# One output bank for all projections, and the position terms of blocks 5 to 7 taken one block earlier

## The chip, the cores and the metric

The kernel runs on the 8 cores of one Trainium2 chip. Each core computes one of the 8 rows of the batch and shares nothing with the others but the weights in memory. The time is that of the slowest core, in microseconds (us) on the device, the median of several runs. Where a core is not named, a profile is that of its slowest core.

## What is computed

One layer for x of 8 x 512 x 128: a layer norm, a recurrence over time on 1024 channels (16 heads of 64) and a small feed-forward net with ternary weights that gates it.

```python
xn = layernorm(x)                       # 512 x 128 for each core
k  = exp(1j * 10 * (xn @ Wk))           # 1024 channels
v  = xn @ Wv
r  = exp(1j * t * freqs)                # rotors, position
out_pos   = real(cumsum(v * r) * conj(r)) / sqrt(t)
out_assoc = real(cumsum(v * conj(shift(k))) * k) / sqrt(t)
s  = (out_pos * g_pos + out_assoc * g_assoc) @ Wo
g  = silu(ternary(gelu(ternary(xn, w_up)), w_down))
out = x + s * g
```

`ternary` divides its input by its root mean square and uses weights of -1, 0 and 1 (the sign, where the magnitude is over half the mean magnitude).

## The kernel before

Channels lie on the 128 partitions, time along the free dimension. The 1024 channels are 8 blocks of 128 (c = 0 to 7). Time is kept in four interleaved rows (t = 4l + r), even ones (r = 0, 2) ahead of odd ones, so that a cumulative sum runs over 256 sums of two.

The program is written out by hand for five engines that meet in semaphores; each engine runs its own list strictly in the order written. PE (TensorE) multiplies, DVE (VectorE) scans and works on PSUM, ACT (ScalarE) makes sines, scaled copies and GELU, POOL (GpSimd) multiplies and adds in SBUF, SP starts the transfers. The product with float32r operands (keys, values, lags, up) is made of three products of high and low parts; products of plain float32 operands appear as two instructions each in the trace.

For each block c:

- **Association term.** PE makes `keys(c)` and `values(c)`. ACT rounds the keys, in turns, to whole turns (`whole`), DVE takes the fraction (`fraction`), ACT makes its sine and cosine (`key_trig`). DVE binds (`bind_even`, `bind_odd`), scans (`scan_assoc`) and sums (`sum_odd`); POOL multiplies with the key (`probe_assoc`, `sum_probed`); PE projects with w_o (`project_assoc`).
- **Position term.** It needs sums of the values over tiles only (`value_sums`, four at a time). ACT scales two of them (`outer_scaled`), DVE combines them (`chunk_weights`), binds them to the rotors (`bind_pos`) and scans (`scan_pos`); POOL turns them back (`turn_back`, `y_sum`); PE multiplies them with four weights made of w_o (`project_parts`), which ACT makes with `part_weights`. `POSITION_AT[c]` tells which position terms are taken in block c.

The position terms stand off by one on PE: in block c it runs `project_parts` for the terms of `POSITION_AT[c - 1]`, and `value_sums` for the first term of `POSITION_AT[c + 1]`. The feed-forward net is spread over blocks 1 to 6: magnitudes and signs of its weights in blocks 1 and 2, `ternary` on DVE and `up` on PE and `hidden` (GELU) on ACT in block 3, `h_back` (16 transposes) and `copy_h` in block 4, `squares` in blocks 4 and 5, `down` in block 5.

At the end PE adds up the output in two banks, one for even and one for odd tiles (`ps_out`): `project_lags` (terms with earlier tiles), `back` (the association part, which was gathered transposed in a bank of its own and copied out by ACT into `projT`), `spread` (the position parts, copied out into `parts`) and the last two blocks of the association term (`assoc_onto_out`). DVE multiplies each half with the gate and adds x, and SP stores it.

At the head PE runs `WARMERS` products of zeros that nothing reads, until the input is there. The weights w_k are split on ACT (`k_high`) and DVE (`k_low`) in three pieces of 128, 384 and 512 columns; those of w_v on ACT and POOL.

## Time and profile before

| | us |
|---|---|
| median of 3 runs | 82.98 (82.42 to 83.07) |
| the profiled execution | 83.27 |
| its span, first to last instruction of the slowest core (core 4) | 81.5 |
| spans of the 8 cores | 79.5 to 81.5 |
| busy on that core: PE, DVE, POOL, ACT | 66.2, 63.9, 59.2, 55.1 |

The time of an execution is 1.8 us more than its longest span. A row of the timeline is: start, length, engine, line, operation, output and inputs, shape, how many instructions, and in brackets how long the engine stood idle ahead of it and whom it waited for. A group's length is from its first start to its last end, and since matmuls are pipelined their ends overlap the next start; for PE the distance between starts tells the rate.

### The profile page before, as it was taken

To read this page: it belongs to the slowest core of one execution; us is meant where nothing else is said; L and a number is where in the kernel's file an instruction comes from. 1 tells how busy PE (TensorE), PEld (TensorE's weight loads), DVE (VectorE), ACT (ScalarE), POOL (GpSimd) and SP (SyncE) were. 2 spreads that over 40 slices of the span, in tenths; PEclk is the share of its full clock that TensorE was granted. 3 is DMA by queue.
4 is the path that set the end of the run, shared out by engine and by line. 5 is a ranking of instruction groups with operands and counts; after the bars stand their busy time and mean duration, and the time that the engine had idled before them with its cause. 6 is when DMAs were issued, how large, how long until landed. Compare 5 with 4: busy or idle time off the path is not lost.

```text
span 81.5 us, 1165 instructions; the slowest of 8 cores (79.5 to 81.5 us)
## 1 busy us (share of the span) xinstructions
PE 66.2 (81%) x321; PEld 47.5 (58%) x321; DVE 63.9 (78%) x142; ACT 55.1 (68%) x137; POOL 59.2 (73%) x66
## 2 busy tenths in 40 slices
PE   3999889489995990899472998979868999999920
PEld 1333467247661760748421884759727987999910
DVE  2299088899999989997998899895929799993160
ACT  4314279479994799993892449998899997690000
POOL 6748345996999789979926999899489789990000
PEclk9999999999999999957999579999999999999999
DMA  1368999400000000000000000000000000000003
GB/s 17 120 115 277 225 230 300 140 0 0 0 4 0 0 0 4 8 0 0 0 0 0 0 0 4 0 0 0 0 0 8 0 4 0 0 0 0 0 26 103
DMA packets 4166, 3.23 MB, mean 40 GB/s; under 512 B 320, under 2 KB 3392, under 8 KB 4160
## 3 DMA queue, kind: packets, MB, share of 16 engines
q1 hardware_dynamic: 4016, 3.15, 14.7%
q8 instruction: 2, 0.03, 0.2%
q14 instruction: 4, 0.03, 0.1%
q10 hardware_dynamic: 144, 0.02, 0.1%
HBM read 2.90 MB, written 0.26 MB: 39 GB/s over the span
## 4 chain that ended last, share of the span: by engine, by line
PE 41%; DVE 30%; ACT 16%; issue 8%; DVEq 1%; ACTq 0%
PE psum L673 10%; PE psum L682 10%; PE psum L703 8%; DVE assoc L368 4%; DVE turn_r L321 4%; DVE psum L361 4%; PE psum L709 3%; ACT w_part L563 3%; ACT h L579 3%; DVE assoc L353 3%; DVE assoc L372 3%; PE psum L768 2%; PE psum L762 2%; PE psum L727 2%; ACT outer L556 2%
## 5 line engine op out<-in xcount | busy, mean ns | idle before, releaser
L262 POOL TENSOR_TENSOR assoc<-assoc,trig 128x1024 f32<-128x1024 f32 x7 | 16.6, 2372 | 6.1 <-DVE assoc L372 6.1
L703 PEld LDWEIGHTS psum<-y,w_part 128*128 128x128 f32 x64 | 10.0, 227 | 3.5 <-issue 2.5
L250 POOL TENSOR_TENSOR turned<-pos_s,rot 128x512 f32<-128x512 f32 x8 | 10.7, 1336 | 0.9 <-DVE pos_s L347 0.8
L703 PE MATMUL psum<-y,w_part 128*128 128x128 f32 x64 | 10.0, 311 | 0.6 <-ACT w_part L563 0.6
L368 DVE TENSOR_TENSOR_SCAN assoc<-psum,assoc 128x255 f32<-128x255 f32 x16 | 10.1, 670 | 0.0
L563 ACT ACTIVATE w_part<-wo,coef 128x128 f32<-128x128 f32 x32 | 10.1, 395 | 0.0
L268 POOL TENSOR_TENSOR assoc<-assoc 128x512 f32<-128x512 f32 x7 | 9.4, 1336 | 0.5
L673 PE MATMUL psum<-warm_pe 128*128 128x512 bf16 x24 | 8.2, 521 | 1.2 <-DVE warm_pe L426 1.2
L331 DVE SCALAR_TENSOR_TENSOR psum<-psum,rot,outer 128x128 f32<-128x128 f32 x16 | 4.9, 354 | 3.2 <-ACT outer L556 2.2
L682 PE MATMUL psum<-xpd_hi,wv_hi 128*128 128x512 f32 x8 | 4.6, 575 | 3.5 <-DVE psum L331 3.1
L682 PE MATMUL psum<-xnT_hi,wv_hi 128*128 128x512 f32 x8 | 3.8, 479 | 4.3 <-DVE psum L361 4.2
L709 PE MATMUL psum<-assoc,wo 128*128 128x512 f32 x12 | 7.0, 670 | 0.0
L556 ACT ACTIVATE outer<-psum,rot 128x128 f32<-128x128 f32 x16 | 4.9, 363 | 2.6 <-PE psum L682 2.6
L321 DVE SCALAR_TENSOR_TENSOR turn_r<-turn_m,psum 128x512 f32<-128x512 f32 x8 | 5.4, 678 | 1.3 <-ACT turn_m L540 1.3
L673 PEld LDWEIGHTS psum<-warm_pe 128*128 128x128 bf16 x24 | 3.0, 128 | 5.9 <-issue 3.8
L361 DVE SCALAR_TENSOR_TENSOR psum<-psum,par,trig 128x512 f32<-128x512 f32 x8 | 6.0, 753 | 0.4
L353 DVE SCALAR_TENSOR_TENSOR assoc<-psum,par,trig 128x510 f32<-128x510 f32 x8 | 5.9, 740 | 0.5 <-ACT trig L550 0.5
L243 POOL TENSOR_TENSOR w_lag<-wo,coef 128x1536 f32<-128x1536 f32 x2 | 5.5, 2766 | 1.0 <-DVE coef L399 1.0
L540 ACT ACTIVATE turn_m<-psum 128x512 f32<-128x512 f32 x8 | 4.7, 583 | 2.1 <-PE psum L682 2.1
L372 DVE TENSOR_TENSOR assoc<-psum,assoc 128x512 f32<-128x512 f32 x8 | 5.5, 690 | 0.2
L716 PE MATMUL psum<-w_lag,wvt 128*128 128x384 f32 x16 | 5.5, 485 | 0.0
L547 ACT ACTIVATE trig<-turn_r 128x512 f32<-128x512 f32 x7 | 4.4, 624 | 1.4 <-DVE turn_r L321 1.4
(134 smaller groups left out, 172.0 us busy)
## 6 DMA issues: line engine op xcount, KB each, us to landing
wk_in<-w_k_dram SPq DMA_DIRECT2D x2, 256.0 KB, 6.0
wv_in<-w_v_dram SPq DMA_DIRECT2D x2, 256.0 KB, 5.5
wo<-w_o_dram SPq DMA_DIRECT2D x1, 512.0 KB, 7.1
wvt<-w_v_t_dram SPq DMA_DIRECT2D x1, 512.0 KB, 8.3
xt<-x_dram SPq DMA_DIRECT2D x1, 256.0 KB, 2.8
wu_in<-w_up_t_dram SPq DMA_DIRECT2D x1, 256.0 KB, 7.0
wd_in<-w_down_t_dram SPq DMA_DIRECT2D x1, 256.0 KB, 7.3
out_dram<-res SPq DMA_DIRECT2D x2, 128.0 KB, 2.3
```

Source lines behind the costliest of these rows:

```text
L250: nc.gpsimd.tensor_tensor(turned[:, :, :, :], pos_s[:, c % 2, :, :].unsqueeze(2).broadcast_to((P, 2, 2, NL)), chunk_rotors(c).unsqueeze(1) ...
L262: nc.gpsimd.tensor_tensor(rows, rows, trig[:, c % NT, :, :], ALU.mult).then_inc(s_aprobe, 1)
L268: nc.gpsimd.tensor_tensor(rows[:, COS, :], rows[:, COS, :], rows[:, SIN, :], ALU.add).then_inc(s_asummed, 1)
L321: nc.vector.scalar_tensor_tensor(turn_r[:, c % 2, :], turn_m[:, c % 2, :], ROUND, ps_k, ALU.subtract, ALU.subtract).then_inc(s_r, 1)
L353: nc.vector.scalar_tensor_tensor(assoc[:, c % NP, :, EVEN, 1:L], ps_v[:, 1:L].unsqueeze(1).broadcast_to((P, 2, L - 1)), gate_assoc[:, c:c ...
L361: nc.vector.scalar_tensor_tensor(ps_assoc, ps_v[:, L:T].unsqueeze(1).broadcast_to((P, 2, L)), gate_assoc[:, c:c + 1], trig[:, c % NT, :, 0 ...
L368: nc.vector.tensor_tensor_scan(row, ps_assoc[:, j, 0:L - 1], row, 0.0, ALU.add, ALU.add).then_inc(s_ascan, 1)
L563: nc.scalar.mul(w_part[:, c, n, :], wo[:, c, :], coef[:, c, n:n + 1]).then_inc(s_wpart, 1)
L673: nc.tensor.matmul(ps_k, warm_pe[:, 0:P], warm_pe[:, :], start=True, stop=True)
L682: last = nc.tensor.matmul(out, w[w_part][:, c * P:(c + 1) * P], data[x_part][:, :], start=(n == 0), stop=(n == 2))
L703: last = nc.tensor.matmul(ps_parts[:, n * NL:(n + 1) * NL], w_part[:, c, n, :], y[:, c % NY, n // 2, :], start=(c == 0 and n == 0), stop=( ...
L709: nc.tensor.matmul(ps_proj, wo[:, c, :], assoc[:, c % NP, COS, :, :].rearrange("p e l -> p (e l)"), start=(c == 0), stop=(c == CB - 3), sk ...
```

## The change

- **Warmers.** 16 instead of 24.
- **Keys.** w_k is no longer scaled by `TURNS` when it is split. ACT's `whole` multiplies by it while it rounds into integers (`turn_n`), and DVE's `fraction` multiplies and subtracts in one operation. `k_low` goes from DVE to POOL: its first piece between two steps of `input_rms`, its second behind them, its third behind block 0's work, and `v_low(2)` from block 0 to block 1.
- **One output bank.** `ps_total` holds 4 tiles x 128 columns. `project_summed` writes each block's association term straight to it, with the term as the stationary operand (four products of 128 columns instead of one of 512). `back`, `projT` and its copy are gone. `project_parts` swaps its operands: two products of 256 columns instead of four of 128. `project_lags` has nine products instead of fifteen, and stands in block 5 ahead of `down` instead of behind block 6. DVE waits once, for the whole output.
- **Position terms.** `POSITION_AT` is `((0,), (1,), (2,), (3, 4), (5, 6), (7,), (), ())` instead of `((0,), (1,), (2,), (3, 4), (5,), (6, 7), (), ())`.
- **Order of work.** ACT makes `part_weights(3)` and `(4)` together in block 2, and in block 3 `outer_scaled(4)` stands behind the first two `hidden` instead of ahead of them, `outer_scaled(5)` behind the third. PE runs `up(0)` and `up(1)` ahead of the projections in block 3, `up(2)` and `up(3)` around the value sums, the product for the threshold ahead of the projections in block 2, and `project_parts` ahead of the value sums of a block's second term.

```diff
-WARMERS = 24
+WARMERS = 16
...
-POSITION_AT = ((0,), (1,), (2,), (3, 4), (5,), (6, 7), (), ())
+POSITION_AT = ((0,), (1,), (2,), (3, 4), (5, 6), (7,), (), ())
...
         def _(pool):
+            def k_low(n):
+                pool.wait_ge(s_wkhi, n + 1)
+                nc.gpsimd.tensor_tensor(piece(wk[1], n), piece(wk_in, n), piece(wk[0], n).bitcast(F32), ALU.subtract).then_inc(s_wklo, 1)
+
             def v_low(n):
...
                 nc.gpsimd.tensor_tensor(rms, rms, rms_eps, ALU.add).then_inc(s_q, 1)
+                k_low(0)
                 pool.wait_ge(s_q, 3)
...
             input_rms()
+            k_low(1)
             v_low(0)
...
                 if c == 0:
+                    k_low(2)
+                if c == 1:
                     v_low(2)
...
             def fraction(c):
-                dve.wait_ge(s_m, c + 1)
+                dve.wait_ge(s_n, c + 1)
                 need(dve, s_trig, c - 1)
-                nc.vector.scalar_tensor_tensor(turn_r[:, c % 2, :], turn_m[:, c % 2, :], ROUND, ps_k,
-                                               ALU.subtract, ALU.subtract).then_inc(s_r, 1)
+                nc.vector.scalar_tensor_tensor(turn_r[:, c % 2, :], ps_k, TURNS, turn_n[:, c % 2, :],
+                                               ALU.mult, ALU.subtract).then_inc(s_r, 1)
...
             dve.wait_ge(s_gate, R)
+            dve.wait_ge(s_out, 1)
             for e in (EVEN, ODD):
-                dve.wait_ge(s_out, e + 1)
...
                 dve.wait_ge(s_res, e + 1)
...
                 need(act, s_r, c - 1)
-                nc.scalar.activation(turn_m[:, c % 2, :], ps_k, ACT.Identity, bias=ROUND).then_inc(s_m, 1)
+                nc.scalar.mul(turn_n[:, c % 2, :], ps_k, TURNS).then_inc(s_n, 1)
...
                 for p in POSITION_AT[c][1:]:
-                    outer_scaled(p)
+                    if c != 3:
+                        outer_scaled(p)
                 if c == 1:
...
                 if c == 2:
+                    part_weights(3)
+                    part_weights(4)
                     rotor_abs(2)
...
                     hidden(1)
+                    outer_scaled(POSITION_AT[3][1])
+                    hidden(2)
                     outer_scaled(POSITION_AT[4][0])
-                    hidden(2)
                     hidden(3)
...
                     outer_scaled(POSITION_AT[c + 1][0])
-                if c + 1 < CB:
+                if c + 1 in (1, 2, 5, 6, 7):
                     part_weights(c + 1)
...
                     nc.scalar.activation(h_rms[:, 2, :], h_rms[:, 1, :], ACT.Identity, bias=RMS_EPS).then_inc(s_heps, 1)
-                    act.wait_ge(s_passoc, CB - 2)
-                    nc.scalar.copy(projT[:, :], ps_proj).then_inc(s_projT, 1)
                     act.wait_ge(s_parts, CB)
-                    nc.scalar.copy(parts[:, :, :].rearrange("p a l -> p (a l)"), ps_parts).then_inc(s_copied, 1)
+                    nc.scalar.copy(parts[:, :, :].rearrange("p n m -> p (n m)"), ps_parts).then_inc(s_copied, 1)
             silu()
...
             def project_parts(c):
+
                 pe.wait_ge(s_y, 2 * (c + 1))
                 pe.wait_ge(s_wpart, 4 * (c + 1))
-                for n in range(4):
-                    last = nc.tensor.matmul(ps_parts[:, n * NL:(n + 1) * NL], w_part[:, c, n, :], y[:, c % NY, n // 2, :],
-                                            start=(c == 0 and n == 0), stop=(c == CB - 1), skip_group_check=True)
+                for side in range(2):
+                    last = nc.tensor.matmul(ps_parts[:, side * 2 * DM:(side + 1) * 2 * DM], y[:, c % NY, side, :], w_part[:, c, 2 * side:2 * side + 2, :].rearrange("p n m -> p (n m)"),
+                                            start=(c == 0 and side == 0), stop=(c == CB - 1), skip_group_check=True)
                 last.then_inc(s_parts, 1)
...
-            def project_assoc(c):
+            def project_assoc(c, e, rows, terms):
+
+                for a in range(2):
+                    for j in range(terms):
+                        last_product = nc.tensor.matmul(ps_out[:, 2 * a + e, :], rows[:, j, :].rearrange("p (l a) -> p a l", a=2)[:, a, :], wo[:, c, :],
+                                                        start=(c == 0 and e == EVEN and a == 0), stop=(c == CB - 1 and j == SIN), skip_group_check=True)
+                return last_product
+
+            def project_summed(c):
                 pe.wait_ge(s_asummed, c + 1)
-                nc.tensor.matmul(ps_proj, wo[:, c, :], assoc[:, c % NP, COS, :, :].rearrange("p e l -> p (e l)"),
-                                 start=(c == 0), stop=(c == CB - 3), skip_group_check=True).then_inc(s_passoc, 1)
+                for e in (EVEN, ODD):
+                    last_product = project_assoc(c, e, assoc[:, c % NP, :, e, :], 1)
+                last_product.then_inc(s_passoc, 1)
...
                 pe.wait_ge(s_laglo, 1)
-                pe.wait_ge(s_r, CB)
-                pe.wait_ge(s_hT, R)
-                for e, later, tiles, lags in ((EVEN, 3, slice(0, 2), slice(0, 3, 2)), (EVEN, 2, slice(0, 1), slice(1, 2)), (EVEN, 1, slice(0, 1), slice(2, 3)),
-                                              (ODD, 3, slice(0, 1), slice(1, 2)), (ODD, 2, slice(0, 1), slice(2, 3))):
+                for later in range(1, R):
                     for w_side, x_side in ((0, 0), (0, 1), (1, 0)):
-                        nc.tensor.matmul(ps_out[e][:, tiles, :], of_time(xnT[x_side], later), lag[w_side][:, lags, :],
-                                         start=(later == 3 and w_side == x_side), stop=False, skip_group_check=True)
+                        nc.tensor.matmul(ps_out[:, 0:later, :], of_time(xnT[x_side], later), lag[w_side][:, 3 - later:3, :],
+                                         start=False, stop=False, skip_group_check=True)
...
                 if 0 < c < CB - 1:
-                    project_assoc(c - 1)
-                for p in POSITION_AT[c][1:]:
-                    value_sums(p)
+                    project_summed(c - 1)
+                if c == 2:
+                    pe.wait_ge(s_wabs, 2)
+                    nc.tensor.matmul(ps_ff[1][:, 0:2], ones[:, :], wabs[:, :], start=True, stop=True).then_inc(s_wsum, 1)
+                if c == 3:
+                    up(0)
+                    up(1)
                 if c:
...
                         project_parts(p)
+                for p in POSITION_AT[c][1:]:
+                    value_sums(p)
+                if c == 3:
+                    up(2)
                 if c + 1 < CB and POSITION_AT[c + 1]:
...
                     lag_products(1).then_inc(s_lag, 1)
-                if c == 2:
-                    pe.wait_ge(s_wabs, 2)
-                    nc.tensor.matmul(ps_ff[1][:, 0:2], ones[:, :], wabs[:, :], start=True, stop=True).then_inc(s_wsum, 1)
                 if c == 3:
-                    for r in range(R):
-                        up(r)
+                    up(3)
                 if c == 4:
...
                 if c == 5:
+                    project_lags()
                     down()
-                if c == 6:
-                    project_lags()
-            pe.wait_ge(s_projT, 1)
-            for r in range(R):
-                back(r)
             pe.wait_ge(s_copied, 1)
...
                 spread(r)
-            pe.wait_ge(s_asummed, CB - 1)
-            for e in (EVEN, ODD):
-                assoc_onto_out(CB - 2, e, assoc[:, (CB - 2) % NP, :, e, :], 1)
             pe.wait_ge(s_last, 1)
-            assoc_onto_out(CB - 1, EVEN, last, 2).then_inc(s_out, 1)
+            project_assoc(CB - 1, EVEN, last, 2)
+            project_summed(CB - 2)
             pe.wait_ge(s_last, 2)
-            assoc_onto_out(CB - 1, ODD, assoc[:, (CB - 1) % NP, :, ODD, :], 2).then_inc(s_out, 1)
+            project_assoc(CB - 1, ODD, assoc[:, (CB - 1) % NP, :, ODD, :], 2).then_inc(s_out, 1)
```

On PE, from `values(6)` in block 5 to the end: of before first. L682 is `values`, L709 and L712 the association term, L703 and L704 `project_parts`, L727 and L734 `project_lags`, L752 and L759 `down`. Before:

```order
L682 MATMUL psum<-xpd_lo,wv_hi 128x512
L682 MATMUL psum<-xpd_hi,wv_lo 128x512
L703 MATMUL psum<-y,w_part 128x128 x4
L752 MATMUL psum<-wd,hT 128x128 x16
L682 MATMUL psum<-xnT_hi,wv_hi 128x512
L682 MATMUL psum<-xnT_lo,wv_hi 128x512
L682 MATMUL psum<-xnT_hi,wv_lo 128x512
L709 MATMUL psum<-assoc,wo 128x512
L703 MATMUL psum<-y,w_part 128x128 x8
```

The same place after (of the nine products of the lags the last two are shown):

```order
L712 MATMUL psum<-wo,assoc 128x128 x4
L704 MATMUL psum<-w_part,y 128x256 x4
...
L734 MATMUL psum<-lag_hi,xnT_lo 128x384
L734 MATMUL psum<-lag_lo,xnT_hi 128x384
L759 MATMUL psum<-wd,hT 128x128 x16
L682 MATMUL psum<-xnT_hi,wv_hi 128x512
L682 MATMUL psum<-xnT_lo,wv_hi 128x512
L682 MATMUL psum<-xnT_hi,wv_lo 128x512
L712 MATMUL psum<-wo,assoc 128x128 x4
L704 MATMUL psum<-w_part,y 128x256 x2
```

The parts of block 6 stood behind `down` and `values(7)`, together with those of block 7; now they stand ahead of the lags, `down` and `values(7)`, together with those of block 5.

On ACT, blocks 4 and 5 of the changed kernel. L554 is `outer_scaled`, L586 `copy_h`, L582 `squares`, L561 `part_weights`, L545 to L548 `key_trig`:

```order
L554 ACTIVATE outer<-psum,rot 128x128 x2
L586 COPY hT<-psum 128x4x128 x4
L582 ACTIVATE h_sq,h_sum<-h 128x512
L554 ACTIVATE outer<-psum,rot 128x128 x2
L561 ACTIVATE w_part<-wo,coef 128x128 x4
L545 ACTIVATE trig<-turn_r 128x512
L546 ACTIVATE trig<-turn_r 128x512
L548 ACTIVATE trig<-trig 128x512
L582 ACTIVATE h_sq,h_sum<-h 128x512 x3
L657 ACTIVATE h_rms<-h_sum 128x4
L561 ACTIVATE w_part<-wo,coef 128x128 x8
```

The first row is new (the pair of block 6, ahead of `copy_h`), and the pair that stood between `key_trig` and the three squares is gone. The last row, the weights of blocks 6 and 7, has its place behind the squares, as before.

On POOL, block 0 and the start of block 1. L264 and L270 are `probe_assoc` and `sum_probed`, L252 to L259 the position term, L237 is `k_low`:

```order
L264 TENSOR_TENSOR assoc<-assoc,trig 128x1024
L270 TENSOR_TENSOR assoc<-assoc 128x512
L252 TENSOR_TENSOR turned<-pos_s,rot 128x512
L258 TENSOR_TENSOR y<-turned 128x128
L259 TENSOR_TENSOR y<-turned 128x128
L237 TENSOR_TENSOR wk_lo<-wk_in,wk_hi 128x512
L264 TENSOR_TENSOR assoc<-assoc,trig 128x1024
```

The low part of w_k for blocks 4 to 7 is new here, in the place that the low part of w_v had.

## Rows read from the trace of the kernel before

**Rows 1.** Page, busy by engine, and one group: busy, mean ns.
```profile
PE 66.2 (81%) x321; PEld 47.5 (58%) x321; DVE 63.9 (78%) x142; ACT 55.1 (68%) x137; POOL 59.2 (73%) x66
...
L250 POOL TENSOR_TENSOR turned<-pos_s,rot 128x512 f32<-128x512 f32 x8 | 10.7, 1336 | 0.9 <-DVE pos_s L347 0.8
```

**Rows 2.** Chain that ended last: start, length, engine, output, line; its end.
```profile
67.00 0.96 PE psum L682 x3
...
68.81 1.78 PE psum L703 x16
70.60 1.73 PE psum L727 x15
72.33 0.99 PE psum L756 x8
...
75.11 1.90 PE psum L768 x16
...
77.11 0.43 DVE res L507
```

**Rows 3.** Timeline of all engines, 1 to 10 us: the head.
```profile
1.24 8.18 PE L673 MATMUL psum<-warm_pe 128*128 128x512 bf16 x24 [1.24 <-DVE warm_pe L426]
...
6.24 1.11 DVE L447 TENSOR_SCALAR xn<-xt,mean_var,small 128x128 f32<-128x128 f32 x4
...
7.09 1.83 PEld L673 LDWEIGHTS psum<-warm_pe 128*128 128x128 bf16 x9 [0.18 <-issue]
...
9.25 0.60 PE L785 MATMUL psum<-signed,xn 128*128 128x128 f32 x4
```

**Rows 4.** Timelines of DVE, POOL and PE, 23 to 28 us: w_k's low part.
```profile
23.08 1.62 DVE L376 SCALAR_TENSOR_TENSOR wk_lo<-wk_in,wk_hi 128x512 fp32r<-128x512 f32 x1
24.62 1.01 DVE L413 TENSOR_TENSOR rot_r<-psum,rot_n 128x384 f32<-128x384 f32 x2
...
24.10 1.73 POOL L250 TENSOR_TENSOR turned<-pos_s,rot 128x512 f32<-128x512 f32 x1
...
26.73 1.30 POOL L239 TENSOR_TENSOR wv_lo<-wv_in,wv_hi 128x512 fp32r<-128x512 f32 x1
...
27.61 0.40 PE L682 MATMUL psum<-xnT_hi,wk_lo 128*128 128x512 f32 x1
```

**Rows 5.** Timelines of ACT and DVE, 32 to 40 us: block 2.
```profile
32.30 1.28 ACT L563 ACTIVATE w_part<-wo,coef 128x128 f32<-128x128 f32 x4
33.47 0.63 ACT L547 ACTIVATE trig<-turn_r 128x512 f32<-128x512 f32 x1
...
36.75 0.60 ACT L575 ACTIVATE psum<-wu_in 128x512 f32<-128x512 f32 x1
...
38.77 0.16 DVE L385 TENSOR_SCALAR wthr<-psum 128x2 f32<-128x2 f32 x1 [0.58 <-PE psum L818]
38.94 0.76 DVE L361 SCALAR_TENSOR_TENSOR psum<-psum,par,trig 128x512 f32<-128x512 f32 x1
```

**Rows 6.** Timelines of DVE, PE and ACT, 48 to 69 us: blocks 4 and 5.
```profile
48.83 0.76 DVE L361 SCALAR_TENSOR_TENSOR psum<-psum,par,trig 128x512 f32<-128x512 f32 x1
...
52.28 0.62 DVE L331 SCALAR_TENSOR_TENSOR psum<-psum,rot,outer 128x128 f32<-128x128 f32 x2 [0.20 <-DVE assoc L372]
...
54.84 1.13 PE L703 MATMUL psum<-y,w_part 128*128 128x128 f32 x8 [0.58 <-ACT w_part L563]
...
56.51 1.04 PE L745 MATMUL psum<-signed,h 128*128 128x128 f32 x8
...
63.15 3.74 PE L752 MATMUL psum<-wd,hT 128*128 128x128 f32 x32
...
66.31 2.43 ACT L563 ACTIVATE w_part<-wo,coef 128x128 f32<-128x128 f32 x8
```

**Rows 7.** Waits by engine, line, releaser: us in total, times, longest.
```profile
DVE psum L331 <- ACT outer L556: 2.2, 3, 1.4
```

**Rows 8.** PE by stretches: stretch, length, busy, instructions, granted clock, DMA share.
```profile
42.00:44.30 2.30, 0.27 (x1) 1.00 0.00 0
44.40:47.90 3.50, 3.50 (x12) 0.52 0.00 0
```

More of the change, by code:

```diff
@@ L149, in build @@
         last = sb("last", [P, 2, L])
-        projT = sb("projT", [P, T])
-        parts = sb("parts", [P, 4, NL])
+        parts = sb("parts", [P, 4, DM])
         res = sb("res", [P, R, DM])
@@ L155, in build @@
         bank = [psum[:, i, :] for i in range(8)]
[L156 removed]
+        ps_k, ps_v, ps_pd, ps_share, ps_total, ps_parts = bank[0:6]
         ps_ff = bank[6:8]
@@ L231, in _ @@
                 sp.wait_ge(s_fin, e + 1)
-                sp.dma_start(out_t[:, e, :, :], parity(res, e)).then_inc(s_store, 16)
+                sp.dma_start(out_t[:, e, :, :], parity(res[:, :, :], e)).then_inc(s_store, 16)
             sp.wait_ge(s_store, 32)
@@ L530, in k_high @@
                 act.wait_ge(s_wk[n // 2], 16)
-                nc.scalar.activation(piece(wk[0], n), piece(wk_in, n), ACT.Copy, scale=TURNS).then_inc(s_wkhi, 1)
+                nc.scalar.copy(piece(wk[0], n), piece(wk_in, n)).then_inc(s_wkhi, 1)
             def v_high(n):
@@ L753, in down @@
                 last.then_inc(s_down, 1)
-            def back(r):
-                nc.tensor.matmul(ps_out[r % 2][:, r // 2, :], of_time(projT[:, :], r), ident, start=False, stop=False, skip_group_check=True)
             def spread(r):
@@ L761, in spread @@
                 for part, sign_ in ((far, ident), (2 + far, ident if r > 1 else neg_ident)):
-                    nc.tensor.matmul(ps_out[r % 2][:, r // 2, :], parts[:, part, :], sign_, start=False, stop=False, skip_group_check=True)
-            def assoc_onto_out(c, e, rows, terms):
-                for a in range(2):
-                    for j in range(terms):
-                        last_product = nc.tensor.matmul(ps_out[e][:, a, :], rows[:, j, :].rearrange("p (l a) -> p a l", a=2)[:, a, :], wo[:, c, :],
-                                                        start=False, stop=(j == SIN), skip_group_check=True)
-                return last_product
+                    nc.tensor.matmul(ps_out[:, r, :], sign_, parts[:, part, :], start=False, stop=False, skip_group_check=True)
             def sums_of_tiles(a):
```

27 lines of the change are left out of this document (9 added, 18 removed).

## The prediction, made before the changed kernel was run

> **What bounds the kernel now.** The execution taken apart has a span of 81.5 us on its slowest core and a time of 83.27 us. The page's first part shows no engine that is full: PE is the busiest with 81% of the span [rows 1]. So the order in which engines wait for each other matters more than any sum. The chain that ended last says where: PE warmers at the head, then mostly DVE through blocks 0 to 3, ACT through blocks 4 and 5, and PE alone from 67.00 to 77 us [rows 2]. I read that chain first, then the timeline of each engine around its changes of hand, then the waits, and last the granted clock by stretches.
>
> **Head: 24 warmers become 16.** The last nine weight loads of the warmers begin at 7.09 and span 1.83 us, so they stand (1.83 - 0.10)/8 = 0.216 us apart (2.4 GHz); the fifteen ahead of them, from 1.24 on, stand 0.4 apart (1.2 GHz). The four xn tiles are ready at 6.24 + 1.11 = 7.35, yet the transposes start at 9.25, straight behind the warmers [rows 3]. Eight fewer warmers are 8 x 0.216 = 1.7 us; they then end at about 7.5, just behind xn, so all of it counts. The bound from below is 0, if an input or the clock takes the place of the warmers (rival C).
>
> **Rounding and the low parts of w_k.** The rounding step keeps its shapes on ACT and DVE (a multiplication into integers for an addition): 0, hidden by nothing and needing nothing. The low parts leave DVE for POOL. The 512-column one holds DVE from 23.08 to 24.62, where the next instruction starts: 1.5 us on the chain [rows 4]. POOL pays 1.30 us (its 512-column subtraction for w_v) and gets back about 0.45, since its `turned` took 1.73 us beside DVE's subtraction and about 1.28 elsewhere [rows 1, 4]. Its own price is between 1.30 and, if a DVE operation slows it as it did `turned`, 1.8; I take 1.30, the same operation on the same shape. The Trainium skill (GPSIMD Engine Reference, 4.1 Engine selection) says of an elementwise operation with two inputs that it belongs on VectorE, GpSimd being about twice as slow. By that page the move would cost POOL twice what it frees on DVE; by the rows it costs 1.30 and frees 1.5, as DVE's own was slow beside POOL.
> What it costs: POOL's y of block 0 ends near 24.6, so w_k's low part is ready near 25.9, while PE reaches the third product of keys(4) near 24.7 (27.61 less the 2.9 that lag products and bind_odd(1) come earlier) [rows 4]. Behind it on PE stand the projections of block 0 and the value sums of block 2; on ACT the rounding of block 4 and everything after it waits for the key. So ACT moves forward by only 2.2 us, DVE by 3.2.
>
> **Block 2.** ACT ends w_part(2) at 33.47 before, 31.3 after. From there to sign(0) it took 36.75 - 33.47 = 3.3 us, and now w_part(3) and w_part(4) stand in between: 2 x 1.17 (33.47 less 32.30) = 2.3. sign(0) ends at 31.3 + 3.3 + 2.3 + 0.6 = 37.5 [rows 5]. DVE loses its wait of 0.58 us for the threshold, whose product now stands ahead of the projections on PE: bind_odd(3) goes from 38.94 to about 35.1 [rows 5]. Its ternary(0) comes at 36.4 and waits 1.1 us for sign(0). That gives back what was won: DVE is 2.7 ahead behind it. Block 3 goes on with the same sequence on either engine, with up(0) and up(1) earlier: bind_odd(4) at 45.9 instead of 48.83 [rows 6].
>
> **Block 4, two position terms.** DVE took 3.45 us from bind_odd(4) to the weights of block 5 (48.83 to 52.28) [rows 6]: they come at 49.3, those of block 6 after bind_even and the scans of block 5 at 52.1. ACT is not late any more: in block 3 its GELU table load no longer stands behind outer_scaled(4), for which it waited, and w_part(4) is out of the way. But PE has value_sums(7) ahead of the transposes of h, and that waits for the weights of block 6: 52.65. The transposes start at 53.4 instead of 56.51 [rows 6], 3.1 us earlier. DVE's waits for ACT for `outer`, 2.2 us in three, go [rows 7].
>
> **Block 5, the term that decides.** PE now takes project_parts(6) here, ahead of the lags, of down and of values(7). It needs w_part(6), and ACT still makes that behind the squares of block 5. ACT's list from the first transpose to w_part(6) was 66.31 + 2.43/2 - 56.51 = 11.0 us; one pair of `outer` (0.5) leaves it: 53.4 + 10.5 = 63.9 us [rows 6]. PE has done values(6), the projection of block 4 and parts(5) by 59.65, so it stands 4.3 us. The same kind of wait, for block 4, cost 0.58 us before, at 54.84 [rows 6]. Queued behind it: parts(6) 0.9; lags, nine products at 0.12 to 0.16 (fifteen took 1.73) 1.1 [rows 2]; down 3.7 [rows 6]; then values(7), for which DVE's bind_odd(7) waits. values(7) starts at 63.9 + 5.8 = 69.7, against 67.00: 2.7 later.
>
> **Tail.** From values(7) to the first `res` took 77.11 - 67.00 = 10.1 us. Removed: one block's parts 0.9, the lags 1.73, the way back 0.99. Added: the even half waits for the odd one, 0.95 (half of 1.90), and PE, no longer filling the time with lags, waits for ACT's copy of the parts, 0.9; the projections in 128-column pieces are 0.1 dearer at most [rows 2]. That is 10.1 - 3.6 + 1.9 = 8.4. Net: +2.7 - 1.7 = +1.1 us, before the clock.
>
> **The clock.** PE's granted clock fell twice, each time right behind a stretch with little work: 42.00 to 44.30 had 0.27 us of it, then 44.40 to 47.90 stood at 0.52 (1.2 GHz) [rows 8]. The wait forecast here is twice as long as any in the record. So I expect it to leave PE at 1.2 GHz when parts(6), the lags and down arrive. For a low stretch of the length seen (3.5 us) half the rate costs at most 3.5/2 = 1.75 us, of which I take 1.6, as small products lose a little less; at the head 1.2 GHz lasted 5.85 us, from 1.24 to 7.09, which bounds the loss at 2.7 [rows 3]. A second low stretch is likely around 46 us, where PE again has little to do; it would push value_sums(6) behind DVE by up to 1.6 us, and before had its own share; I take 0.5. The Trainium skill (TensorE: Matmul & The Clock Gate, HAM oscillation) describes the same sequence, bursts that each start at half clock after a wait; the trace agrees with 0.52.
>
> **Sum.** 83.27 + 1.1 + 1.6 + 0.5 = 86.5 us against this execution; the median of the three runs, 82.98, lies 0.3 lower, which gives 86.2.
>
> **The rivals.**
> A. *The wait without the clock.* PE keeps 2.4 GHz through a wait of 4.3 us; nothing in the record is as long, and the shorter ones were followed by a fall. 82.98 + 1.1 = 84.1.
> B. *Faster: w_part(6) is there in time.* The place is ACT between the first transpose of h and project_parts(6); for no wait it must be there at 59.65, 4.3 us earlier than I find, and at about 62.8 the sum without clock loss turns to no change. Then values(7) starts at 59.65 + 5.8 = 65.4 and the tail is 1.7 shorter: 82.98 - 1.6 - 1.7 = 79.7. For it speaks that DVE waited 2.2 us for `outer` [rows 7], so ACT was late there and everything behind moves with it; against it that the 10.5 us behind the transposes are ACT's own busy work.
> C. *The head or POOL gives less.* Few warmers leave PE at 1.2 GHz for the keys (5.8 us at half speed at most, most of it behind DVE and ACT: 1.2 us), or POOL's extra 1.3 us comes through whole at keys(4). Then 87.5.
> D. *Nothing to be seen.* The wait is 3 us instead of 4.3 and the clock takes little: within 82.15 to 83.8.
>
> **How the numbers follow.** Forecast 0.56, A 0.14, C 0.10, B 0.10, D 0.10. One per cent is 0.83 us, about what a measurement can tell from none. Slower by over 1% are the forecast, A (1.3% above, with half its own error below the limit: 0.10 of 0.14) and C: 0.76. Same: D and the rest of A, 0.14. Faster: B, 0.10. The range leaves out B's faster end and a case with the full 2.7 us of clock and C together: from 83.2 (a wait of 3.4 us, no clock loss) to 88.2 (1.1 + 2.7 + 1.6 above 82.98, cut by 0.2). The likeliest case alone spans 85.0 to 87.5.
>
> **What would show it.** In the profile after: first transposes near 7.5 us; the 512-column low part of w_k on POOL near 24.6 and a wait of PE and ACT for it; DVE's ternary waiting for ACT's sign; the h transposes near 53.4; a wait of PE `psum<-w_part,y` for ACT's w_part of about 4 us near 60 to 64, with the granted clock near 0.5 behind it; values(7) near 71, and then no wait of DVE before the last scans, but one of 4 to 5 us before `res`. The forecast is wrong if that wait is under 3 us, or if DVE's block 4 ends more than 2 us away from 54.

## The result and the profile after

| | before | after |
|---|---|---|
| median, us (4 runs each, on one chip) | 82.92 (82.42 to 83.07) | 88.89 (88.82 to 89.06) |
| ratio | | 1.073, 95% interval 1.069 to 1.078 |
| slowest span; the execution's time | 81.5; 83.27 | 87.3 (core 5); 89.06 |
| spans of the 8 cores | 79.5 to 81.5 | 85.1 to 87.3 |

In some executions the cores of one die run at a lower granted clock and take longer; medians are over all executions, ratios over the others alone. The changed kernel is 6.0 us slower; forecast were 3.2 us, and 88.89 lies 0.7 us above the range. The page after, its first part and the clock's row (the span in 40 slices of 2.2 us, in tenths of full speed); it answers to [rows 1]:

```profile
PE 66.4 (76%) x303; PEld 49.5 (57%) x303; DVE 61.7 (71%) x139; ACT 54.7 (63%) x136; POOL 60.3 (69%) x69
...
PEclk9999999859999999957998589999975569999995
```

PE, DVE, ACT and POOL are busy for as long as before, within 2.2 us each, in a span that is 5.8 us longer: what came is waiting and a lower clock. The clock's row has four dips: near 18, 38 and 50 us, and the longest near 67, at three quarters of the span. The end of the chain after, beside [rows 2] (start, length, engine, output, line):

```profile
64.83 0.73 ACT h_sq L582 x2
65.79 1.18 ACT w_part L561 x4
67.10 2.05 PE psum L704 x4
69.15 2.24 PE psum L734 x9
71.39 3.57 PE psum L759 x32
74.97 0.69 PE psum L682 x3
```

ACT's squares and w_part lead into PE's parts of block 6, the lags (L734), down (L759) and values(7) (L682). PE's own timeline there, with the waits in brackets, answers to [rows 6]:

```profile
56.42 1.04 PE L752 MATMUL psum<-signed,h 128*128 128x128 f32 x8
...
61.90 1.10 PE L704 MATMUL psum<-w_part,y 128*128 128x256 f32 x4 [1.43 <-ACT w_part L561]
67.10 2.05 PE L704 MATMUL psum<-w_part,y 128*128 128x256 f32 x4 [4.10 <-ACT w_part L561]
...
74.72 0.47 PE L682 MATMUL psum<-xnT_hi,wv_hi 128*128 128x512 f32 x1
```

The same four products took 1.10 us at 61.90 and 2.05 behind the wait of 4.10. Two stretches of PE, of the view by stretches (stretch, length, then busy time of PE, PEld, DVE, ACT and POOL with the number of instructions, granted clock, DMA share, GB/s):

```profile
62.90:67.10 4.20, 0.10 (x1) 0.03 (x1) 3.20 (x6) 3.98 (x13) 4.12 (x5) 0.68 0.00 0
67.10:71.20 4.10, 4.10 (x14) 3.74 (x15) 0.00 (x0) 1.12 (x5) 3.79 (x3) 0.50 0.01 4
```

PE has 0.10 us of work in 4.2, and then works at 0.50 of the clock (1.2 GHz) for 4.1 us. The waits after (engine and what waited, releaser: total, times, longest) show who paid:

```profile
DVE assoc L359 <- PE psum L682: 9.4, 1, 9.4
...
PE psum L704 <- ACT w_part L561: 5.5, 2, 4.1
```

DVE stood 9.4 us for values(7), although it had long been ready. The head after, beside [rows 3] (ACT's row waits for a transfer):

```profile
1.24 6.17 PE L673 MATMUL psum<-warm_pe 128*128 128x512 bf16 x16 [1.24 <-DVE warm_pe L427]
...
6.57 1.12 DVE L448 TENSOR_SCALAR xn<-xt,mean_var,small 128x128 f32<-128x128 f32 x4
...
7.25 0.82 PE L781 MATMUL psum<-signed,xn 128*128 128x128 f32 x4
...
7.76 0.30 ACT L529 CAST wk_hi<-wk_in 128x128 fp32r<-128x128 f32 x1 [0.67 <-DMA wk_in<-w_k_dram]
```

So the transposes start 2.0 us earlier than in [rows 3]. The clock's first dip, on PE of the slowest core, by stretch and by product:

```profile
16.60:20.60 4.00, 4.00 (x11) 2.94 (x10) 3.82 (x9) 4.00 (x12) 3.20 (x2) 0.57 0.01 2
...
16.89 0.63 PE L682 MATMUL psum<-xnT_hi,wv_hi 128*128 128x512 f32 x1
...
26.75 0.39 PE L682 MATMUL psum<-xnT_hi,wk_lo 128*128 128x512 f32 x1
```

The products from 16.89 on stand 0.43 us apart, where such products stand 0.23 apart at the full clock. The last row is the third product of keys(4). On core 3, which kept the full clock there, it came earlier and had waited for POOL (as on cores 0, 2, 6 and 7):

```profile
26.23 0.50 PE L682 MATMUL psum<-xnT_hi,wk_lo 128*128 128x512 f32 x1 [1.07 <-POOL wk_lo L237]
```

DVE in block 2 to 4, beside [rows 5] and [rows 6]:

```profile
29.42 0.56 DVE L382 TENSOR_TENSOR lag_lo<-psum,lag_hi 128x384 fp32r<-128x384 f32 x1 [0.51 <-ACT lag_hi L565]
...
38.49 0.75 DVE L392 SCALAR_TENSOR_TENSOR wu<-h,wthr,psum 128x512 fp32r<-128x512 f32 x1 [0.98 <-ACT psum L573]
...
47.00 0.76 DVE L367 SCALAR_TENSOR_TENSOR psum<-psum,par,trig 128x512 f32<-128x512 f32 x1
...
54.94 0.62 DVE L337 SCALAR_TENSOR_TENSOR psum<-psum,rot,outer 128x128 f32<-128x128 f32 x2 [1.79 <-ACT outer L554]
```

bind_odd(4) (47.00) is 1.8 us earlier than before. But DVE then waits 1.79 us for `outer` of block 6, and the transposes of h start at 56.42 against 56.51: by there the whole gain of blocks 0 to 4 is gone. PE shows why (the dip at 38 us held nobody up: no engine waits for PE between 37 and 42 us):

```profile
47.82 0.80 PE L682 MATMUL psum<-xnT_hi,wv_hi 128*128 128x512 f32 x1 [0.89 <-DVE psum L367]
...
50.54 1.22 PE L712 MATMUL psum<-wo,assoc 128*128 128x128 f32 x8
...
53.14 0.58 PE L682 MATMUL psum<-xpd_hi,wv_hi 128*128 128x512 f32 x1
```

```profile
47.82:50.54 2.72, 2.72 (x6) 2.15 (x7) 2.48 (x5) 2.71 (x5) 2.18 (x4) 0.50 0.01 3
```

The six products from 47.82 on (values(5), keys(7)) took 2.7 us up to 50.54, at 0.50 of the clock, and value_sums(6), on which `outer` waits, came at 53.14. The cores of this one execution show what that costs. From bind_odd(4) to the transposes of h cores 2, 3 and 7, at 1.00 from 46 to 52 us, took 8.1 us; cores 0 and 6, where the low clock began earlier, 8.7; cores 1, 4 and 5 took 9.4 to 9.5.

### The profile page after: what moved, and what is told of

It is laid out like the page before. It is cut to its first block, busy times and chain, and to the rows that moved or that the text cites. A ratio compares the mean times of both kernels' runs of the same rounds, so it can differ in the third digit from the quotient of the medians.

```text
span 87.3 us, 1127 instructions; the slowest of 8 cores (85.1 to 87.3 us)
## 1 busy us (share of the span) xinstructions
PE 66.4 (76%) x303; PEld 49.5 (57%) x303; DVE 61.7 (71%) x139; ACT 54.7 (63%) x136; POOL 60.3 (69%) x69
## 4 chain that ended last, share of the span: by engine, by line
PE 40%; ACT 25%; DVE 16%; DMA 10%; issue 6%; SPq 0%; DVEq 0%; ACTq 0%
PE psum L682 13%; ACT w_part L561 7%; PE psum L726 6%; DMA wv_in<-w_v_dram 6%; PE psum L712 5%; PE psum L704 5%; PE psum L759 4%; DMA xt<-x_dram 4%; ACT h_sq L582 3%; PE psum L734 3%; PE psum L766 2%; ACT trig L548 2%; ACT outer L554 2%; ACT turn_n L538 2%; DVE psum L337 2%
## 5 line engine op out<-in xcount | busy, mean ns | idle before, releaser
L264 POOL TENSOR_TENSOR assoc<-assoc,trig 128x1024 f32<-128x1024 f32 x7 | 16.6, 2370 | 4.5 <-DVE assoc L378 4.5
L704 PE MATMUL psum<-w_part,y 128*128 128x256 f32 x32 | 9.2, 420 | 5.5 <-ACT w_part L561 5.5
L252 POOL TENSOR_TENSOR turned<-pos_s,rot 128x512 f32<-128x512 f32 x8 | 10.2, 1279 | 1.2 <-DVE pos_s L353 0.7
L561 ACT ACTIVATE w_part<-wo,coef 128x128 f32<-128x128 f32 x32 | 10.0, 396 | 0.0
L704 PEld LDWEIGHTS psum<-w_part,y 128*128 128x128 f32 x32 | 6.1, 207 | 6.8 <-POOL y L259 4.5
L712 PEld LDWEIGHTS psum<-wo,assoc 128*128 128x128 f32 x64 | 9.4, 212 | 0.7
L270 POOL TENSOR_TENSOR assoc<-assoc 128x512 f32<-128x512 f32 x7 | 8.9, 1275 | 0.6
L712 PE MATMUL psum<-wo,assoc 128*128 128x128 f32 x64 | 9.2, 292 | 0.0
L554 ACT ACTIVATE outer<-psum,rot 128x128 f32<-128x128 f32 x16 | 5.0, 365 | 4.8 <-PE psum L682 4.8
L682 PE MATMUL psum<-xnT_hi,wv_hi 128*128 128x512 f32 x8 | 4.8, 601 | 3.9 <-DVE psum L367 3.9
L673 PE MATMUL psum<-warm_pe 128*128 128x512 bf16 x16 | 6.2, 572 | 1.2 <-DVE warm_pe L427 1.2
L682 PE MATMUL psum<-xpd_hi,wv_hi 128*128 128x512 f32 x8 | 4.4, 552 | 3.0 <-DVE psum L337 2.6
L666 ACT COPY parts<-psum 128x512 f32<-128x512 f32 x1 | 0.6, 586 | 9.3 <-PE psum L704 9.3
L327 DVE SCALAR_TENSOR_TENSOR turn_r<-psum,turn_n 128x512 f32<-128x512 f32 x8 | 5.5, 682 | 1.1 <-ACT turn_n L538 1.1
L538 ACT ACTIVATE turn_n<-psum 128x512 int32<-128x512 f32 x8 | 4.7, 591 | 2.3 <-PE psum L682 2.3
L682 PE MATMUL psum<-xnT_hi,wk_hi 128*128 128x512 f32 x8 | 4.2, 521 | 2.0 <-DVE turn_r L327 1.4
```

Of the source, the lines that this page charges most:

```text
L252: nc.gpsimd.tensor_tensor(turned[:, :, :, :], pos_s[:, c % 2, :, :].unsqueeze(2).broadcast_to((P, 2, 2, NL)), chunk_rotors(c).unsqueeze(1) ...
L264: nc.gpsimd.tensor_tensor(rows, rows, trig[:, c % NT, :, :], ALU.mult).then_inc(s_aprobe, 1)
L270: nc.gpsimd.tensor_tensor(rows[:, COS, :], rows[:, COS, :], rows[:, SIN, :], ALU.add).then_inc(s_asummed, 1)
L538: nc.scalar.mul(turn_n[:, c % 2, :], ps_k, TURNS).then_inc(s_n, 1)
L554: nc.scalar.mul(outer[:, c % 2, j, :], ps_sums[:, 1, j, :], phase_of(c, row, 1)).then_inc(s_outer, 1)
L561: nc.scalar.mul(w_part[:, c, n, :], wo[:, c, :], coef[:, c, n:n + 1]).then_inc(s_wpart, 1)
```

## The experiments

Each kernel is compared with the kernel before on its own chip (83.0, 83.1 and 83.2 us in the three groups). "Position terms back" means `POSITION_AT` of before in the changed kernel.

**1. Position terms back.**

```diff
-POSITION_AT = ((0,), (1,), (2,), (3, 4), (5, 6), (7,), (), ())
+POSITION_AT = ((0,), (1,), (2,), (3, 4), (5,), (6, 7), (), ())
```

> The changed kernel with the positions of before: block 5 taken in block 4, blocks 6 and 7 both in block 5; all else stays changed. Theory W: the parts of block 6 stand behind down and values(7) again, so their late weights hold nobody; two parts (0.9 us more) come back into the tail; values(7) near 66 us; 80.5 to 82.5 us, below the kernel before. Rival T (one bank and POOL's low parts are the loss): 84 us or more, since they are all still there.

Measured: 80.63 us (79.73 to 80.85), ratio 0.969 (0.960 to 0.979). On its slowest core values(7) starts at 65.40 and the first `res` at 74.67; after, at 74.72 and 83.11. The table of positions alone makes the change slower: it costs 8.3 us, and everything else in the change gains 2.4. Of the 9.3 us by which values(7) is late, 2.9 are there at the transposes of h (53.56 to 56.42), 6.5 come behind them; the tail gives back 0.9.

**2. The weights of blocks 5 and 6 early.** ACT makes them in block 4 right behind `whole(7)`.

```diff
+                if c == 4:
+                    part_weights(5)
+                    part_weights(6)
...
-                if c + 1 in (1, 2, 5, 6, 7):
+                if c + 1 in (1, 2, 7):
```

> The changed kernel with one edit: ACT makes the projection weights of blocks 5 and 6 at the start of block 4's other work (behind the rounding of block 7), where it stood idle for 2.85 us ahead of the scaled sums of block 6, instead of behind block 4 and behind the squares of block 5. Theory W (PE's wait of 4.10 us for the weights of block 6, and the low clock behind it, are the loss): no wait of PE for them, parts(6) near 60 to 61 us instead of 67.10, values(7) near 67 instead of 74.7, granted clock 1.0 through the lags and down; 88.9 - 7.7 = 81.2 us, between 80.5 and 82.5. Rival T (the single output bank, whose even half now waits for the odd one, and the shift of work to POOL cost more than they bring, whatever PE waits for): still over 84.5 us.

Measured: 82.92 us (81.20 to 84.56), ratio 0.983 (0.973 to 0.994). The ratio rests on two of the five executions, 81.20 and 81.72; by them the weights' place costs about 7.4 us, near the 7.7 expected. The timeline (of the execution of 82.92) has no wait for w_part behind block 4. But PE's wait in block 4, 1.42 us in the changed kernel, is longer:

```profile
56.01 0.79 PE L685 MATMUL psum<-xpd_hi,wv_hi 128*128 128x512 f32 x1 [2.64 <-DVE psum L337]
```

The eight weight copies (2.3 us of ACT, from 52.30) now stand ahead of `outer` of block 6, which follows at 54.64, and PE waits for what DVE makes of it. On the four cores whose clock did not fall there, the way from bind_odd(4) to the transposes was 8.7 us, against 8.1 on such cores of the changed kernel.

**3. Zero products in PE's long wait.** 16 products of zeros into the parts' bank (values unchanged) ahead of the parts of block 6.

```diff
                     for p in POSITION_AT[c - 1]:
+                        if p == 6:
+                            for _ in range(16):
+                                nc.tensor.matmul(ps_parts, warm_pe[:, 0:P], warm_pe[:, :], start=False, stop=False, skip_group_check=True)
                         project_parts(p)
```

> The changed kernel with 16 products of zeros added by PE into the parts' bank between the parts of block 5 and those of block 6, where PE otherwise stands idle (16 x 0.216 = 3.5 us of the 4.10); they change no value. It takes the idle time away and leaves the wait for the weights. Theory W with the clock as a separate term: parts(6) starts at the same time, 67.1 us, but parts(6), lags and down run at 2.4 GHz: 5.8 us to values(7) instead of 7.6, so 88.9 - 1.8 = 87.1 us, and the granted clock is 1.0 from 66 to 72 us. If the clock does not follow idle time: 88.9. If the low clock were the whole of the loss: 83 to 84.

Measured: 86.88 us (86.78 to 90.57), ratio 1.048 (1.040 to 1.056): 2.0 us less. PE's timeline and the two stretches:

```profile
62.63 3.62 PE L813 MATMUL psum<-warm_pe 128*128 128x512 bf16 x16
66.90 1.10 PE L704 MATMUL psum<-w_part,y 128*128 128x256 f32 x4 [0.66 <-ACT w_part L561]
...
72.57 0.48 PE L682 MATMUL psum<-xnT_hi,wv_hi 128*128 128x512 f32 x1
```

```profile
62.60:66.90 4.30, 3.65 (x17) 1.50 (x16) 3.29 (x6) 4.08 (x13) 4.14 (x6) 1.00 0.00 0
66.90:72.50 5.60, 5.60 (x44) 5.50 (x45) 0.00 (x0) 1.12 (x5) 3.85 (x3) 1.00 0.01 3
```

The parts start no earlier, but from them to values(7) it takes 5.67 us and not 7.62. The lower clock is a cost of its own on top of the wait: 1.95 us. By cores, the way from the transposes of h to values(7) is 16.4 us on all eight here and 17.9 to 19.4 in the changed kernel, so the clock costs 1.5 to 3.0 us there.

**4. Block 3 filled too.** Experiment 3, and five zero products behind `up(2)`, three behind `up(3)`.

```diff
                 if c == 3:
                     up(2)
+                    for _ in range(5):
+                        nc.tensor.matmul(ps_parts, warm_pe[:, 0:P], warm_pe[:, :], start=False, stop=False, skip_group_check=True)
...
                 if c == 3:
                     up(3)
+                    for _ in range(3):
+                        nc.tensor.matmul(ps_parts, warm_pe[:, 0:P], warm_pe[:, :], start=False, stop=False, skip_group_check=True)
```

> The kernel of e3 (the changed kernel with 16 products of zeros in PE's wait of block 5), with 8 more products of zeros in block 3, 5 behind up(2) and 3 behind up(3), where PE waits 1.21 and 0.9 us. Theory K (the low clock from about 47 to 51 us follows those idle stretches, and by it PE's value sums of block 6, ACT's scaling and DVE's weights of block 6 come late): granted clock 1.0 from 46 to 52, values(5) and keys(7) take 1.4 us instead of 2.7, DVE's wait of 1.8 us for ACT in block 4 falls to about 0.5, and 86.9 - 1.3 = 85.6 us. Rival: those engines are late by themselves and the clock costs nothing there: 86.9 as e3.

Measured: 85.62 us (85.49 to 86.22), ratio 1.031 (1.027 to 1.036): another 1.3. PE and DVE in its block 4:

```profile
47.69 0.50 PE L682 MATMUL psum<-xnT_hi,wv_hi 128*128 128x512 f32 x1 [0.21 <-DVE psum L367]
...
49.18 1.09 PE L712 MATMUL psum<-wo,assoc 128*128 128x128 f32 x8
...
53.44 0.62 DVE L337 SCALAR_TENSOR_TENSOR psum<-psum,rot,outer 128x128 f32<-128x128 f32 x2 [0.42 <-ACT outer L554]
```

values(5) and keys(7) take 1.5 us where they took 2.7, and DVE's wait for `outer` is 0.42 where it was 1.79. From bind_odd(4) (46.88) to the transposes of h (54.92) it is 8.0 us, after it was 9.4. Together the two fills take 3.3 us off: that much of the changed kernel's time is the low clock in these two places (the kernel before has a low stretch of its own, [rows 8]).

**5. Only PE's order.** The changed kernel, with the parts of block 6 behind values(7).

```diff
                 if c:
-                    for p in POSITION_AT[c - 1]:
+                    for p in ((), (0,), (1,), (2,), (3, 4), (5,), (6, 7), ())[c]:
                         project_parts(p)
```

> The changed kernel with one move on PE alone: the parts of block 6 go behind values(7), together with those of block 7, as they stood before; position terms, weights and all other engines are as in the changed kernel. Theory (what costs is that the lags, down and values(7) are queued behind the waiting parts): lags 1.1 and down 3.7 start at 63.0 behind parts(5), values(7) at 67.8 instead of 74.7, tail as with the positions of before, 9.3 instead of 8.4: 88.9 - 6.9 + 0.9 = 82.9 us. Rival (what costs is that the work of block 6 is made early and delays DVE and ACT in blocks 4 and 5, however PE is ordered): 86 to 88.

Measured: 82.44 us (81.81 to 83.09), ratio 0.992 (0.989 to 0.996).

```profile
61.55 1.10 PE L704 MATMUL psum<-w_part,y 128*128 128x256 f32 x4 [1.43 <-ACT w_part L561]
...
63.73 3.74 PE L759 MATMUL psum<-wd,hT 128*128 128x128 f32 x32
67.22 0.48 PE L682 MATMUL psum<-xnT_hi,wv_hi 128*128 128x512 f32 x1
```

Nothing on ACT, DVE or POOL was moved, and 6.45 of the 8.3 us are gone. What remains against experiment 1 is 1.8 us. It is there at the transposes of h (56.07 and 53.56), so it lies in block 4, which has the second position term here.

**6. Only the table, in the kernel before.** The edit of experiment 1, reversed, in the kernel before.

> The kernel before with nothing but the new positions (blocks 5 and 6 in block 4, block 7 in block 5): 24 warmers, two output banks, low parts of w_k on DVE, lags behind block 6. Theory W: the same wait, as ACT makes the weights of block 6 behind the squares there too, near 67 us; then parts(6) 0.9 (1.6 at the low clock), down 3.7 (5.3), values(7) near 73 to 74 instead of 67.0, one block's parts less in the tail: 87 to 89 us. Rival P (taking a position term earlier only moves DVE's work and costs nothing by itself): 82.5 to 84 us.

Measured: 92.65 us (91.79 to 92.75), 9.6 more than the 83.0 of its group: far above what was expected. Only one of the six executions, 92.51, would count for a ratio, so none is given. PE in blocks 4 and 5:

```profile
57.22 0.68 PE L682 MATMUL psum<-xpd_hi,wv_hi 128*128 128x512 f32 x1 [2.02 <-DVE psum L331]
...
58.55 3.24 PE L745 MATMUL psum<-signed,h 128*128 128x128 f32 x16
...
70.05 2.05 PE L703 MATMUL psum<-y,w_part 128*128 128x128 f32 x8 [4.07 <-ACT w_part L563]
71.89 4.96 PE L752 MATMUL psum<-wd,hT 128*128 128x128 f32 x32
```

The wait for w_part(6) is the same, 4.07 us. But it ends at 70.05, where the expectation had it end near 67 as in the changed kernel. The transposes come at 58.55, 2.0 us later than in [rows 6]; the sixteen span 3.24 us, before 2.42; w_part(6) is there 11.5 us behind their start instead of 10.7; and down, at the low clock, takes 5.0 us instead of 3.7. The cores divide the first part: on cores 0 to 3 and 7 the clock did not fall at 56 to 61 us, and bind_odd(4) to the transposes took 9.7 us, against 7.7 before. ACT works without a wait in that stretch (49.45 to 56.45), as w_part(4) is still made here, ahead of `outer` of block 6. On cores 4 to 6 the fall adds 0.5 ahead of the transposes' start and 0.5 behind it. So the table costs 8.3 us in the new kernel and about 9.6 in the old one, where ACT's list is fuller.

**7. The same with zero products.** Experiment 6 and the 16 products of experiment 3.

> The kernel before with the position terms taken early (92.65 us), plus 16 zero products ahead of the parts of block 6, which start while PE waits 4.07 us for their weights. In its profile the parts, down and the third of values(7)'s products behind that wait took from 70.05 to 76.60, 6.55 us, where they would take about 4.6 at the full clock. Theory: the clock behind the wait costs 2 us there too, so 90.7; the rest of the +9.7 us over the kernel before stands ahead of the wait. Rival: the +9.7 is mostly clock (more falls than the one filled here), then filling shifts it less than 0.5: 92.2 to 92.7.

Measured: 90.45 us (89.97 to 90.64), ratio 1.088 (1.079 to 1.097): 2.2 less, near the 2.0 of experiment 3. So most of the 9.6 us stands ahead of the wait or is the wait.

**8. Part of the early weights.** Position terms back, and w_part(5) alone behind `whole(7)`, where ACT otherwise stood for 3.6 us.

> The kernel of e2 (the changed kernel with the positions of before), with ACT making the weights of block 5 in block 4's idle time, behind the rounding of block 7. Theory W (PE is the bound behind block 5, and it still waited 1.43 us for these weights at 59.05): the wait goes, everything behind comes about 1.2 us earlier, as squares and key_trig on ACT do too: 80.6 - 1.2 = 79.4 us. Rival: DVE's scans of block 7 or ACT's list set the end, then 80.3 to 80.9, no change.

Measured: 79.35 us (79.28 to 79.46), ratio 0.954 (0.952 to 0.956), as expected. Its cores run the same program and differ in their clock (span, mean granted clock):

```profile
core 1: 76.5 us, clock 0.961
core 2: 77.7 us, clock 0.956
core 3: 76.0 us, clock 1.000
```

Where the clock falls matters more than how much: on core 1 it fell at 14 to 21 us, and values(7) came 0.3 us later than on core 0; on core 2 it fell at 36 to 40 us, without a delay at bind_odd(4), and at 46 to 52, and values(7) came 1.6 us later.

**9. The same with block 3 filled.**

> The version with the positions of before and the weights of block 5 early (79.35 us), plus zero products into the accumulating bank in block 3: five behind up(2), three behind up(3), values unchanged. In its profile the cores whose granted clock was 1.000 throughout had spans of 76.0 to 76.2 us, the others, at 0.956 to 0.973, 76.5 to 77.7. Theory: the fall of the clock behind the idle stretch near 46 us is what divides them, so with the stretch filled all cores are of the first kind: slowest span about 76.3, time 77.9 us (-1.4). Rival: the divided cores differ by something else (their inputs' arrival); then 79.3, or 79.6 to 80 if the zero products also hold up PE.

Measured: 78.54 us (78.33 to 78.81), ratio 0.947 (0.940 to 0.955). All eight spans lie between 76.1 and 76.6 us. The gain is 0.8 us where 1.4 were expected: cores 1, 2, 4 and 6 still had 0.969 to 0.978, from falls at 14 to 21 us (1 and 6) and at 36 to 40 us (2 and 4). It is the fastest version here, 10.4 us below the changed kernel and 4.7 below the one before in its group.

**10. 24 warmers again.** Experiment 1 with `WARMERS = 24`.

> The kernel of e2 with 24 warmers instead of 16. If each of the eight costs what it takes, 8 x 0.216 = 1.7 us: 82.3. If the other waits of the head (the transfer of w_v, DVE's operation beside POOL) would have held it anyway, less: 81.2 to 82. If the fewer warmers had brought a low clock later on that 24 avoid: 80.6 or less.

Measured: 81.11 us (81.00 to 83.58), ratio 0.975 (0.972 to 0.977): +0.5, not +1.7. At bind_odd(4) its slowest core is 1.95 us behind that of experiment 1 (48.31 and 46.36), at the transposes of h only 0.42 (53.98 and 53.56), and it stays so. Between them the other core lost its lead to the clock. The stretch here:

```profile
48.00:50.00 2.00, 1.11 (x6) 0.75 (x5) 1.87 (x4) 1.98 (x4) 1.44 (x4) 1.00 0.00 0
```

And in experiment 1, where PE has more to do in it and goes at half the clock:

```profile
48.00:50.00 2.00, 2.00 (x7) 1.57 (x6) 1.76 (x4) 1.99 (x5) 1.92 (x4) 0.50 0.01 4
```

The runs on record go further than these two cores. From bind_odd(4) to the transposes of h a core at full clock takes 5.7 us in either kernel; such cores reach the transposes at 52.23 (core 3 of experiment 1) and 53.93 us (core 5 here), so the eight warmers do cost their 1.7 us. But with 16 warmers the slowest core is another one: in four of the five executions of experiment 1 it has a clock of 0.951 or 0.952 and a span of 78.8 to 79.1 us, while the cores above 0.96 end by 78.1; the fifth has no such core and took 79.73 us. In the three shortest executions here the slowest cores have 0.996, 0.997 and 0.965, and 79.3 or 79.4. At 14 to 21 us, too, the clock fell on 1 to 3 of the 8 cores in the profile of each of the nine kernels with 16 warmers, and on no core of the four with 24. Experiments 1 and 10 differ in the warmers alone (3 cores and none), with one profile each; all thirteen profiles say the same, so fewer warmers are the likely reason.

**11. The 512-column low part of w_k back on DVE.** Experiment 1 with `k_low(2)` on DVE, ahead of `rotor_r(1)`, and `v_low(2)` in POOL's block 0.

> The kernel of e2 with the 512-column low part of w_k on DVE again, at its old place behind block 0's scans, instead of on POOL. By the rows of before it holds DVE 1.5 us beside POOL; POOL gets 1.3 us back. Theory: DVE is 1.5 us later in block 1, but ACT, which waits for keys(4), less; the chain goes by ACT through block 2, so the end comes 0.5 to 1.2 us later: 81.1 to 81.8 us. Rival (POOL's 1.3 us are what is late): 80.0 or less.

Measured: 81.80 us (81.67 to 82.53), ratio 0.989 (0.984 to 0.995): 1.2 us more than experiment 1 by the medians, 1.6 by the ratios. Its timeline of DVE and POOL:

```profile
22.31 1.60 DVE L380 SCALAR_TENSOR_TENSOR wk_lo<-wk_in,wk_hi 128x512 fp32r<-128x512 f32 x1
...
23.32 1.73 POOL L252 TENSOR_TENSOR turned<-pos_s,rot 128x512 f32<-128x512 f32 x1
```

And in the changed kernel, where it stands on POOL:

```profile
22.86 1.28 POOL L252 TENSOR_TENSOR turned<-pos_s,rot 128x512 f32<-128x512 f32 x1
...
25.05 1.29 POOL L237 TENSOR_TENSOR wk_lo<-wk_in,wk_hi 128x512 fp32r<-128x512 f32 x1
```

On POOL both operations take 1.3; with one on each engine, overlapping, 1.6 and 1.7. The Trainium skill (SBUF — State Buffer, SBUF: two separate sides) says that DVE and GpSimd have a pair of ports in common, and that a DVE operation with two SBUF inputs and a GpSimd operation that reads SBUF shut each other out. The trace agrees, with 1.73 against 1.28 us.

## Why the prediction came out as it did

The mechanism behind block 4 was right and its largest term nearly exact; the time was 2.6 us too low against this execution (86.5 and 89.06), since block 4 was sized 1.4 us too small and the blocks ahead of it came 1.1 us late. By its own steps:

- **Head.** Forecast: transposes near 7.5. They came at 7.25, right behind the warmers; xn was ready 0.3 us later than before. Hit. But bind_odd(0) was 1.24 us earlier (15.85 and 17.09) and not 1.7: ACT waited 0.52 us for the transfer of w_v and 0.46 for an operation of DVE that took 1.05 us beside POOL instead of 0.71 (L425, at 11.42).
- **Low part of w_k.** Forecast: 1.30 on POOL, 1.5 off DVE, POOL's `turned` back at 1.28. Measured: 1.29 and 1.28, and 1.2 to 1.6 us more when it is undone. Hit in size and sign. The wait of keys(4) for POOL is there too, 1.07 us on core 3, where 1.2 were forecast. On the slowest core the low clock from 16.6 us on took its place: PE came to that product at 26.75 without a wait, 0.5 us behind core 3. The page named in the prediction (the Trainium skill, GPSIMD Engine Reference, 4.1 Engine selection) would keep the operation on VectorE; the run decides for POOL here.
- **Block 2.** Forecast: the threshold's wait gone, ternary waits 1.1 us for the sign, bind_odd(4) at 45.9. Measured: 0.98 and 47.00. The wait is a hit, so it is ACT that sets the pace, and ACT was 0.9 us late: sign(0) ended at 38.39 where 37.5 was forecast. About 0.5 of this is the head, and 0.3 the low clock (0.57) at 16.6 to 20.6 us, which the forecast did not have (bind_odd(4) at 46.59 on core 3 and 47.00 here, of which 0.1 was there at bind_odd(0)). The remaining 0.3 were not traced. DVE's own wait of 0.51 us for `lag_hi` cost nothing, since DVE waited for ACT's sign behind it.
- **Block 4.** Forecast: weights of block 6 on DVE at 52.1, transposes of h at 53.4, with 0.5 us in the sum for a second low stretch. Measured: 54.94 and 56.42. **This is the step that failed:** "it would push value_sums(6) behind DVE by up to 1.6 us, and before had its own share; I take 0.5". bind_odd(4) was 1.1 late, and from it to the transposes it took 9.4 us where 7.5 and the 0.5 stood: 1.4 too little. Experiment 4 divides it: without the fall the way is 8.0 us. So the fall costs 1.4, 0.9 more than the 0.5 taken, and 0.5 is PE's own list between values(5) and value_sums(6) (4.0 us at full clock), for which DVE still waits 0.42 us by way of `outer`, where the forecast let DVE set the pace. A mechanism named with a bound of 1.6 was put in at a third of it, because the kernel before has a similar fall. But there it stands at 44.40 to 47.90 [rows 8], ahead of bind_odd(4); here, on the slowest core, on the products from 47.82 on, in front of value_sums(6). The cores of the same execution bear it out: 8.1 us on cores 2, 3 and 7, where the clock stayed up.
- **Block 5.** Forecast: 10.5 us from the transposes to w_part(6), PE stands 4.3. Measured: 10.7 and 4.10. Hit. Experiment 5 shows that what stands behind the waiting parts on PE costs, and not the wait itself: 6.45 us.
- **The clock behind the wait.** Forecast 1.6, bounds 0 and 2.7. Measured 1.8 by the start of values(7) (7.62 for 5.8), 1.95 by experiment 3. Hit on this core; rival A (no loss) fell. The bound of 2.7 was too low, though: cores 2 and 7 lost 3.0 (19.4 us from the transposes to values(7) for 16.4 in experiment 3). The Trainium skill (TensorE: Matmul & The Clock Gate, HAM oscillation) reckons such a loss as half the time spent at the low clock; the trace agrees roughly, 1.95 us of about 4.
- **Tail.** Forecast 8.4 from values(7) to the first `res`; measured 74.72 to 83.11, 8.4. Hit.
- **Sum.** values(7) was forecast at 71.8 with both clock terms, and came at 74.7: 1.1 up to bind_odd(4), 1.4 in block 4, 0.2 in w_part(6) and 0.2 behind it. Behind the first `res` 0.2 came back (5.95 us to the end of the execution instead of 6.16). The range did not go wrong by the clock: its upper end, 88.2, has both stretches at their bounds, 2.7 and 1.6, and they cost 1.8 and 1.4 on the slowest core. What it had no slack for is the 1.1 us of the early blocks and the 0.5 of PE's list in block 4.

Rival B (weights in time) did not happen; experiment 2 made it happen and gives about 81.5 for it instead of 79.7; there the early copies lengthen block 4. Rival C's low clock came, though not at the keys behind the warmers but at 16.6 us, and cost about 0.3 us; POOL's 1.3 us came through as a wait of 1.07 us on core 3, and not on the slowest core. Rival D fell with the wait of 4.10.
